# Unordered adds within an expert, a first expert that begins without sums, and a first projection that waits for its weights alone

## The chip, the cores and the metric

The kernel runs on one core of a Trainium2 chip. A core has five engines with an instruction queue each: TensorE (PE in the profile, with its weight loads as PEld), VectorE (DVE), ScalarE (ACT), GpSimd (POOL) and SyncE (SP, which here only issues transfers). Sixteen DMA engines move data between HBM and the on-chip buffers. The metric is the device time of one execution in microseconds (us), the median of several.

## The reference

Two transformer layers with a layer norm after every residual, on x of 4 batches, 1024 tokens and 256 features, in float32. What matters here, cut and in short form:

```python
x = layernorm(x + window_attention(x))      # 16 heads, window 64, rotary angles
x = layernorm(x + gated_ffn(x))
x = layernorm(x + linear_attention(x))      # 64 random features
x = layernorm(x + block(x))

def block(x):                               # 8 experts, each token to 2 of them
    x = x + causal_attention(layernorm(x)) @ Wproj
    flat = layernorm(x).reshape(4096, 256)
    gates = softmax(flat @ Wgate)
    top_inds = top_k(gates, 2)
    pos = cumsum(mask, axis=0) * mask - 1           # place of a token within its expert
    keep = (pos < 1024) & mask                      # capacity 1024 per expert
    exp_in[e, pos] = flat[token]                    # (8, 1024, 256)
    hmid = gelu(exp_in @ W1 + b1)                   # 256 -> 1024
    exp_out = hmid @ W2 + b2                        # 1024 -> 256
    moe[token] += exp_out[e, pos] * gate            # scatter-add
    return x + moe
```

## The kernel before, in words

**Two stages.** `attend_and_pass_on` (to about 1345 us of the span) does everything up to the routing of the tokens, for the four batches, whose stages are laid into one another. `experts` does the eight experts and the last layer norm.

**What sets the order in the first stage.** A planner (class `Plan`) describes each small step as an operation with an engine, an estimated cost and the steps it needs, and lists them greedily into one fixed program for each engine. The engines then run their programs in order and wait on semaphores. Where the planner sees TensorE idle, it puts dummy matmuls (L828) ahead of an operation. The routing of a batch is described in `describe_route` (L475): "index" finds each token's two experts, "position" (TensorE, L866 to L869) counts the tokens ahead of it in its expert, "gates" (L1333 to L1339) works out its two weights, "spot" (L1347 to L1358) its slot numbers, and "place" (L1362 on) the entries which GpSimd scatters into the table of slots in HBM ("scatter", L623), beside the tokens' rows ("put", L630). "spot" and "gates" may come in either order, and "place" needs both.

**The start.** `set_up` has SP load, one after the other, the window attention's weights `wqkv0` and the table of angles `cossin` (L2319); both count on one semaphore, `first_weights`. TensorE's first projection (L948) waits for both, as does DVE's first rotation (L1381), which alone reads the angles. The projected queries and keys of each head group go by way of HBM into the layout that the scores need (SP's loads L778, and L785 for the maxima, `b_mrow`).

**Constants.** Other weights and constants ("later", `load_later`, L641) are issued by SP among these loads. The last of them writes zeros into 128 rows of HBM behind the 4096 rows of `x4_dram` (in the trace `before_last_norm`): a slot that no token takes points at these spare rows. Further copies of zeros take them as their source.

**The experts.** Each expert has 1024 slots, held as two banks of 512 columns. For experts 0 to 6 the products go by a scheme of seven instead of eight block products (`hidden` for the first layer, `values` for the second), which needs sums of the inputs (`x_sums` on DVE, L2067 to L2070), of the weights, and of results. `begin(n)`, `middle(n)` and `end(n)` issue the seven products of one pair of 128 hidden features. The bank `a` takes x11 first; ACT keeps a copy of it (`keep_first`, L1959) before x21 is added to it. Expert 7 (`FINAL`) is done in eight plain products, in pieces (`LAST_PIECES`), its outputs at L1915.

**The adds.** The outputs of a tile of 128 slots (`ye`) are weighted by ACT (L1981; for the last expert by DVE, L2180 to L2183) and added to the tokens' rows by an indirect, accumulating DMA which GpSimd issues (`add_rows`, L1743), tiles 4 to 7 before 0 to 3. Each add waits until all before it have landed:

```python
def add_rows(e, t, column, before):
    if before:
        pool.wait_ge(s.summed, 16 * before)
```

DVE waits on the same semaphore before it writes `ye` anew (L2164, L2170, L2179), and SP waits for all 64 adds (L1709) before it reads the rows for the last layer norm.

## Time and profile before

| what | value |
|---|---|
| median of 3 runs | 1819.02 us (1818.78 to 1819.64) |
| profiled execution | 1819.52 us |
| its span | 1817.4 us |
| mean granted TensorE clock | 0.974 |
| PE busy | 1693.4 us (93%) |
| DVE busy | 1216.3 us (67%) |
| ACT busy | 926.3 us (51%) |
| POOL busy | 871.7 us (48%) |
| adds L1743 on POOL | 64, 1596 ns mean; 274.0 us of POOL's idling before them |

The span reaches from the first to the last instruction of the profile; the execution's own time has some 2 us around it. Busy time is summed over the whole span. "Idle before" is the time that an engine stood before an instruction, with what ended it. The granted clock is a share of TensorE's full speed: 1.0 is 2.4 GHz and 0.5 is 1.2 GHz.

### The profile page before, as it was taken

What the parts mean: (1) busy time and instruction counts of PE and PEld (TensorE: products, weight loads), DVE (VectorE), ACT (ScalarE), POOL (GpSimd) and SP (SyncE); (2) the same over time, 40 slices, a digit from 0 to 9 for tenths busy, and PEclk for the clock granted to TensorE, in tenths of its full rate; (3) what the DMA queues carried; (4) which work ended last, traced back from release to release, by engine and by line L of the source; (5) the groups of instructions that cost most, each with busy time, mean ns of one, the idle gap of its engine ahead of it and who ended that gap; (6) DMA issues with size and microseconds to landing.
All of it is one profiled execution on the core that took longest, in us unless ns stands there. A gap on an engine that the chain in (4) does not pass through costs nothing.

```text
span 1817.4 us, 36028 instructions
## 1 busy us (share of the span) xinstructions
PE 1693.4 (93%) x12015; PEld 1124.9 (62%) x12015; DVE 1216.3 (67%) x2638; ACT 926.3 (51%) x1961; POOL 871.7 (48%) x1323
## 2 busy tenths in 40 slices
PE   7899998999999999999999999999869999999990
PEld 5666765665567656555765655554456777777770
DVE  4557677868657787774779767788447666666504
ACT  2455463656665355566555656666623444333323
POOL 3674664532458674234858524337352433333233
PEclk9999999999999899999999999999989999999995
DMA  4925247042154403205540412341221433333126
GB/s 134 178 72 70 37 107 141 4 69 78 41 78 78 93 14 52 61 32 72 95 72 6 53 43 56 41 96 27 72 94 61 93 90 90 90 90 67 22 29 196
DMA packets 106065, 131.40 MB, mean 72 GB/s; under 512 B 15882, under 2 KB 77467, under 8 KB 105744
## 3 DMA queue, kind: packets, MB, share of 16 engines
q1 hardware_dynamic: 91552, 117.70, 30.4%
q0 software_dynamic: 14336, 11.41, 4.6%
q8 instruction: 103, 1.69, 0.4%
q14 instruction: 74, 0.61, 0.2%
HBM read 53.96 MB, written 38.01 MB: 51 GB/s over the span
## 4 chain that ended last, share of the span: by engine, by line
PE 68%; DVE 11%; issue 5%; DMA 4%; ACT 4%; POOL 4%; SPq 1%; DVEq 0%; POOLq 0%; ACTq 0%
PE b_psum L1789 19%; PE b_psum L734 8%; PE b_psum L1009 8%; PE b_psum L995 7%; PE b_psum L948 7%; PE b_psum L982 6%; DMA before_last_norm<-b_ye,b_ids 3%; DVE b_mneg L1398 2%; PE b_psum L745 2%; DVE b_mhalf L1398 2%; PE b_psum L975 2%; ACT b_probs L1134 2%; PE b_psum L740 2%; PE b_psum L978 1%; PE b_psum L1017 1%
## 5 line engine op out<-in xcount | busy, mean ns | idle before, releaser
L1134 ACT ACTIVATE b_probs<-b_psum 128x512 f32<-128x512 f32 (+3 forms) x896 | 417.8, 544 | 182.9 <-PE b_psum L995 181.2
L1398 DVE TENSOR_REDUCE b_mneg<-b_psum 128x2 f32<-128x384 f32 (+5 forms) x608 | 332.0, 591 | 85.7 <-PE b_psum L982 84.6
L1497 POOL TENSOR_SCALAR_AFFINE_SELECT b_probs<-b_probs 128x512 f32<-128x512 f32 (+1 forms) x400 | 240.0, 612 | 285.5 <-ACT b_probs L1134 274.8
L982 PE MATMUL b_psum<-b_qk 96*128 96x192 bf16 (+4 forms) x1280 | 293.4, 295 | 3.2 <-DVE b_mneg L1398 1.1
L995 PE MATMUL b_psum<-b_qk 99*128 99x192 bf16 (+5 forms) x1344 | 262.6, 290 | 10.8 <-DMA b_qk<-b_mrow 5.3
L1743 POOL DMA_INDIRECT before_last_norm<-b_ye,b_ids x64 | 102.1, 1596 | 274.0 <-DMA before_last_norm<-b_ye,b_ids 152.1
L1009 PE MATMUL b_psum<-b_probs,b_v 128*32 128x192 f32 (+4 forms) x2688 | 198.0, 415 | 3.9 <-POOL b_probs L1497 3.0
L982 PEld LDWEIGHTS b_psum<-b_qk 96*128 96x128 bf16 x1280 | 123.4, 99 | 94.5 <-issue 25.8
L1398 DVE TENSOR_REDUCE b_mhalf<-b_psum 128x1 f32<-128x512 f32 x256 | 165.0, 680 | 14.7 <-PE b_psum L982 14.3
L1513 POOL TENSOR_TENSOR b_rot<-b_product 128x128 f32<-128x128 f32 x256 | 113.3, 476 | 124.8 <-PE b_psum L967 53.8
L995 PEld LDWEIGHTS b_psum<-b_qk 99*128 99x128 bf16 x1344 | 113.2, 98 | 91.9 <-issue 22.3
L1381 DVE TENSOR_TENSOR b_product<-b_psum,b_cossin 128x512 f32<-128x512 f32 x128 | 87.7, 687 | 58.2 <-PE b_psum L948 52.4
L1009 PEld LDWEIGHTS b_psum<-b_probs,b_v 128*32 128x32 f32 x2688 | 68.8, 109 | 92.8 <-issue 66.5
L948 PE MATMUL b_psum<-b_wqkv,b_xt 128*128 128x384 f32 x320 | 117.4, 495 | 0.5 <-ACT b_xt L1040 0.3
L978 PE MATMUL b_psum<-b_causal_q,b_id 128*128 128x128 bf16 (+2 forms) x352 | 86.8, 247 | 3.6 <-DVE b_mneg L1398 1.9
L1519 POOL TENSOR_TENSOR b_split<-b_rest,b_split 128x512 bf16<-128x512 f32 x64 | 74.4, 1163 | 29.8 <-ACT b_split L1153 29.4
L975 PE MATMUL b_psum<-b_mask_q,b_id 128*128 128x384 bf16 (+1 forms) x256 | 83.3, 328 | 5.5 <-DMA b_qk<-b_split 3.6
L1981 ACT ACTIVATE b_ye<-b_ye,b_slot_gates 128x256 f32<-128x256 f32 x56 | 23.8, 496 | 121.2 <-DVE b_ye L2167 121.2
L630 POOL DMA_INDIRECT slot_rows<-b_y,b_write_at x64 | 64.6, 1009 | 27.5 <-issue 16.7
L1141 ACT ACTIVATE b_v<-b_psum 128x128 f32<-128x128 f32 x128 | 34.9, 278 | 82.9 <-DVE b_product L1381 82.8
L948 PEld LDWEIGHTS b_psum<-b_wqkv,b_xt 128*128 128x128 f32 x320 | 57.6, 191 | 29.2 <-issue 1.4
L623 POOL DMA_INDIRECT slots<-b_entry,b_write_at x64 | 63.8, 998 | 19.5 <-issue 16.8
(289 smaller groups left out, 3301.3 us busy)
## 6 DMA issues: line engine op xcount, KB each, us to landing
b_qk<-b_split SPq DMA_DIRECT2D x372, 128.0 KB, 5.3
slot_rows<-before_last_norm SPq DMA_DIRECT2D x32, 256.0 KB, 3.8
b_qk<-in_W SPq DMA_DIRECT2D x8, 1024.0 KB, 7.3
b_xg<-slot_rows SPq DMA_DIRECT2D x16, 512.0 KB, 9.5
b_w<-in_W SPq DMA_DIRECT2D x8, 1024.0 KB, 7.9
before_last_norm<-b_early SPq DMA_DIRECT2D x4, 1024.0 KB, 4.4
b_o<-before_last_norm SPq DMA_DIRECT2D x4, 1024.0 KB, 6.0
before_last_norm<-b_o SPq DMA_DIRECT2D x4, 1024.0 KB, 4.5
```

The lines of the kernel that those rows point to most:

```text
L734: ins = pe.matmul(out[:, D * t:D * t + D], lhs[:, c, P * (2 * k + t):P * (2 * k + t + 1)], rhs[:, c, :], start=(c == 0), stop=(c == NC - 1))
L948: ins = pe.matmul(u.psum[:, plan.bank[x], 0:384].rearrange("p (a g y) -> p a g y", a=3, g=2), x_rows[:, c, P * t:P * t + P], (u.wqkv0 if n ...
L975: pe.matmul(out, u.id16[:, :], u.mask_q[:, :, WQ - (e - a):WQ], start=True, stop=True, skip_group_check=True)
L978: pe.matmul(out[:, :, P * t - a:P * t - a + P], u.id16[:, :], u.causal_q[:, :].unsqueeze(1).broadcast_to([P, len(heads), P]), start=True, ...
L982: ins = pe.matmul(out[:, i, :], q[0:KS, h, P * t:P * t + P], q[0:KS, HG + h, a:e], start=not last, stop=True, skip_group_check=True)
L995: ins = pe.matmul(out[:, i, :], q[0:KM, HG + h, P * t:P * t + P], q[0:KM, h, a:e], start=True, stop=True, skip_group_check=True)
L1009: ins = pe.matmul(sums_of(g, h2)[32 * h:32 * h + 32, a - BANK * h2:e - BANK * h2], u.v[:, g % 4, t, (HD + 1) * h:(HD + 1) * h + 32], probs ...
L1134: act.activation(probs_of((g, h2, t), a, e)[:, heads[0]:heads[-1] + 1, :], bank, ACT.Exp, scale=SCALE).then_inc(s.exp_done, 1)
L1398: dve.tensor_reduce(out, in_bank(("max",) + x[1:], heads, e - a), AX.X, ALU.max, negate=True).then_inc(s.max_read, 1)
L1497: ins = pool.affine_select(out=block, in_=block, pattern=[[0, HG], [1 if ahead else -1, z - y]], compare_op=ALU.is_ge, fill=none, base=y - ...
L1513: ins = pool.tensor_tensor(out[:, :, :, HALF * y:HALF * y + HALF], straight[:, :, :, HALF * y:HALF * y + HALF], crossed[:, :, :, HALF * (1 ...
L1789: return pe.matmul(out, weights, x, start=first, stop=True, skip_group_check=True)
```

## The change

- The adds of one expert no longer wait for each other. The first add of an expert waits until all of the expert before have landed. Two semaphores count them, one for tiles 4 to 7 and one for tiles 0 to 3. So that no two empty slots of an expert point at the same row, there are 1024 spare rows instead of 128, and the write of zeros grows from 128 KB to 1 MB (in pieces of 1 KB).
- In the first expert TensorE begins with the four products of x11 and x21 for the first two n (`without_sums`), which need no sums, and then goes on in the order of before without them. ACT keeps both first banks at the start.
- The first projection waits for `wqkv0` alone; DVE's first rotation waits for `cossin`.
- In the planner's description "gates" follows "spot".

```diff
             add(("position", r, b), "PE", 1.2 * size, ("index", r, b))
-            add(("gates", r, b), "DVE", 0.7 + 0.45 * size, ("gexp", r, b), ("index", r, b))
             add(("spot", r, b), "DVE", 1.1 + 0.4 * size, ("position", r, b), ("index", r, b),
                 *[self.known(kind, TOPK - 1, NT - 1, b - 1) for kind in ("put", "scatter") if not r])
+            add(("gates", r, b), "DVE", 0.7 + 0.45 * size, ("gexp", r, b), ("spot", r, b))
             add(("place", r, b), "DVE", 0.9 + 0.4 * size, ("spot", r, b), ("gates", r, b))
...
-        sp.dma_start(x4_dram[N:N + P, :], a["spare_rows"]).then_inc(later, 16)
+        sp.dma_start(x4_dram[N:N + CAP, :].rearrange("(n p) d -> p n d", p=P),
+                     a["spare_rows"].unsqueeze(1).broadcast_to([P, CT, D])).then_inc(later, 16)
...
                     if t == 0 and not g:
-                        pe.wait_ge(first_weights, 32)
+                        pe.wait_ge(first_weights, 16)
...
                     if not n:
-                        dve.wait_ge(first_weights, 32)
+                        dve.wait_ge(angles_in, 16)
...
-        "c_empty": np.repeat(np.stack([N + np.arange(P), 0 * np.arange(P)], 1).reshape(1, 2 * P), E_ * CT, 0).astype(np.uint32),
+        "c_empty": np.tile(np.stack([N + np.arange(CAP), 0 * np.arange(CAP)], 1).reshape(CT, 2 * P), (E_, 1)).astype(np.uint32),
...
-            def add_rows(e, t, column, before):
-
-                if before:
-                    pool.wait_ge(s.summed, 16 * before)
+            def wait_for_expert(e):
+
+                for added in s.summed_high, s.summed_low:
+                    pool.wait_ge(added, 16 * (e + 1) * CT // 2)
+
+            def add_rows(t, column):
+
                 pool.indirect_dma_start(
                     out=x4_dram, out_offset=bass.IndirectOffsetOnAxis(ap=u.ids[:, column:column + 1], axis=0),
-                    in_=u.ye[:, t, :], in_offset=None, bounds_check=N + P - 1, oob_is_err=True,
-                    compute_op=ALU.add).then_inc(s.summed, 16)
+                    in_=u.ye[:, t, :], in_offset=None, bounds_check=N + CAP - 1, oob_is_err=True,
+                    compute_op=ALU.add).then_inc(s.summed_high if t >= CT // 2 else s.summed_low, 16)
...
                     pool.wait_ge(s.y_done, CT * e + n + 1)
-                    add_rows(e, t, CT * e + t, CT * e + n)
+                    if e and not n:
+                        wait_for_expert(e - 1)
+                    add_rows(t, CT * e + t)
             for piece, tiles in enumerate(LAST_PIECES):
                 pool.wait_ge(s.y_last, piece + 1)
+                if not piece:
+                    wait_for_expert(FINAL - 1)
                 for t in tiles:
-                    add_rows(FINAL, t, CT * FINAL + t, CT * FINAL + t)
+                    add_rows(t, CT * FINAL + t)
...
+                def without_sums():
+
+                    for n in range(2):
+                        multiply(banks(n)[0], w[:, 0, P * n:P * n + P], x11, True).then_inc(s.a_ready, 1)
+                    pe.wait_ge(s.taken, 2)
+                    for n in range(2):
+                        pe.wait_ge(s.s1_done, n + 1)
+                        multiply(banks(n)[0], w[:, 1, P * n:P * n + P], x21, False).then_inc(s.a_ready, 1)
...
                     if m >= 2:
                         pe.wait_ge(s.h11_done, m - 1)
-                    if n == 1 and e:
-                        pe.wait_ge(s.y12_done, e)
-                    multiply(a, w[:, 0, some], x11, True).then_inc(s.a_ready, 1)
+                        if n == 1 and e:
+                            pe.wait_ge(s.y12_done, e)
+                        multiply(a, w[:, 0, some], x11, True).then_inc(s.a_ready, 1)
...
+                if not e:
+                    without_sums()
                 begin(0)
...
                 for n in range(HF):
-                    keep_first(HF * e + n)
+                    if not e and not n:
+                        keep_first(0)
+                        keep_first(1)
+                    if e or n >= 2:
+                        keep_first(HF * e + n)
...
                 if e:
-                    dve.wait_ge(s.summed, 16 * (CT * (e - 1) + 4))
+                    dve.wait_ge(s.summed_high, 16 * e * CT // 2)
...
-            for n in ("wqkv0", "cossin"):
-                sp.dma_start(made[n][:], a[n]).then_inc(first_weights, 16)
+            sp.dma_start(u.wqkv0[:, :, :, :], a["wqkv0"]).then_inc(first_weights, 16)
+            sp.dma_start(u.cossin[:, :, :, :], a["cossin"]).then_inc(angles_in, 16)
```

Two pieces of the engines' programs show what moves. First TensorE at the start of the first expert: `b_xgt` is the turned input (x11 and its like), `b_x_sums` its sums, `b_qk` the weights and `b_w_sums` theirs. Before:

```order
L1783 MATMUL b_psum<-b_id,b_xg 128x128 x16
L1789 MATMUL b_psum<-b_xgt,b_qk 128x512
L1789 MATMUL b_psum<-b_x_sums,b_w_sums 128x512 x2
L1789 MATMUL b_psum<-b_xgt,b_qk 128x512 x3
L1789 MATMUL b_psum<-b_x_sums,b_w_sums 128x512
L1789 MATMUL b_psum<-b_x_sums,b_qk 128x512
L1789 MATMUL b_psum<-b_xgt,b_w_sums 128x512
L1789 MATMUL b_psum<-b_x_sums,b_w_sums 128x512
L1789 MATMUL b_psum<-b_xgt,b_qk 128x512 x3
```

and now:

```order
L1792 MATMUL b_psum<-b_id,b_xg 128x128 x16
L1798 MATMUL b_psum<-b_xgt,b_qk 128x512 x4
L1798 MATMUL b_psum<-b_x_sums,b_w_sums 128x512 x2
L1798 MATMUL b_psum<-b_xgt,b_qk 128x512
L1798 MATMUL b_psum<-b_x_sums,b_w_sums 128x512
L1798 MATMUL b_psum<-b_x_sums,b_qk 128x512
L1798 MATMUL b_psum<-b_xgt,b_w_sums 128x512
L1798 MATMUL b_psum<-b_x_sums,b_w_sums 128x512
L1798 MATMUL b_psum<-b_xgt,b_qk 128x512 x2
```

Four products on unsummed inputs now stand ahead of the first that reads sums, where there was one; the three that moved up are gone from the places behind.

Second DVE at the routing of the first batch: `b_gsum` and `b_gate` belong to "gates", `b_kvm_mt<-b_am,b_psum` to `b_write_at` to "spot", which reads TensorE's positions, and L1398 (L1399 now) are the maxima of the causal attention's scores. Before:

```order
L1422 TENSOR_TENSOR b_o<-b_psum,b_rden 128x4x64
L1333 TENSOR_REDUCE b_gsum<-b_am 128x8
L1334 RECIPROCAL b_gsum<-b_gsum 128x8
L1336 TENSOR_TENSOR b_kvm_mt<-b_am 128x64 x2
L1338 TENSOR_REDUCE b_gate<-b_kvm_mt 128x16
L1339 TENSOR_TENSOR b_gate<-b_gate,b_gsum 128x16
L1347 TENSOR_TENSOR b_kvm_mt<-b_am,b_psum 128x64 x2
L1349 TENSOR_REDUCE b_place<-b_kvm_mt 128x16
L1350 TENSOR_SCALAR b_keep<-b_place 128x16
```

and now:

```order
L1423 TENSOR_TENSOR b_o<-b_psum,b_rden 128x4x64
L1348 TENSOR_TENSOR b_kvm_mt<-b_am,b_psum 128x64 x2
L1350 TENSOR_REDUCE b_place<-b_kvm_mt 128x16
L1351 TENSOR_SCALAR b_keep<-b_place 128x16
L1352 TENSOR_SCALAR b_place<-b_place 128x16
L1353 SCALAR_TENSOR_TENSOR b_place<-b_expert,b_place 128x16
L1354 TENSOR_SCALAR b_keep<-b_keep 128x16
L1359 TENSOR_TENSOR b_write_at<-b_place,b_keep 128x16
L1399 TENSOR_REDUCE b_mneg<-b_psum 128x4
L1334 TENSOR_REDUCE b_gsum<-b_am 128x8
```

The five rows of "gates", which stood between the last division (`b_o`) and "spot", now begin behind "spot" and behind one row of maxima.

## Rows read from the trace of the kernel before

**Rows 1.** Page, part 4: the chain that ended last, share of the span by line

```profile
PE b_psum L1789 19%; PE b_psum L734 8%; PE b_psum L1009 8%; PE b_psum L995 7%; PE b_psum L948 7%; PE b_psum L982 6%; DMA before_last_norm<-b_ye,b_ids 3%; DVE b_mneg L1398 2%; PE b_psum L745 2%; DVE b_mhalf L1398 2%; PE b_psum L975 2%; ACT b_probs L1134 2%; PE b_psum L740 2%; PE b_psum L978 1%; PE b_psum L1017 1%
```

**Rows 2.** Chain in order of time, the last add: start us, us, what

```profile
1784.03 0.70 issue
1784.73 3.56 DMA before_last_norm<-b_ye,b_ids
```

**Rows 3.** Timeline of the tail: start, us, engine, line, operation, [idle before <-releaser]

```profile
1716.21 1.55 POOL L1743 DMA_INDIRECT before_last_norm<-b_ye,b_ids  x1 [13.81 <-ACT b_ye L1981]
...
1742.88 0.69 DVE L2180 TENSOR_TENSOR b_ye<-b_psum,b_qk 128x512 f32<-128x512 f32 x1 [22.27 <-DMA before_last_norm<-b_ye,b_ids]
...
1768.71 7.17 PE L1915 MATMUL b_psum<-b_w,b_hid 128*128 128x256 f32 x32 [0.56 <-ACT b_hid L1952]
...
1776.38 0.56 DVE L2183 TENSOR_SCALAR b_ye<-b_ye,b_slot_gates 128x256 f32<-128x256 f32 x1
```

**Rows 4.** Timeline of the first expert's beginning, PE, ACT and DVE

```profile
1359.08 1.08 PE L1789 MATMUL b_psum<-b_xgt,b_qk 128*128 128x512 f32 x2
...
1360.19 0.60 ACT L1959 ACTIVATE b_s<-b_psum 128x512 f32<-128x512 f32 x1
...
1362.18 0.69 DVE L2070 TENSOR_TENSOR b_x_sums<-b_xgt,b_x_sums 128x512 f32<-128x512 f32 x1
...
1362.93 3.50 PE L1789 MATMUL b_psum<-b_x_sums,b_w_sums 128*128 128x512 f32 x4 [2.77 <-DVE b_x_sums L2070]
...
1366.26 2.74 PE L1789 MATMUL b_psum<-b_xgt,b_qk 128*128 128x512 f32 x6
...
1372.27 2.74 PE L1789 MATMUL b_psum<-b_xgt,b_qk 128*128 128x512 f32 x6
```

**Rows 5.** Windows: stretch, busy PE PEld DVE ACT POOL, granted clock, DMA share, GB/s

```profile
1359.00:1360.20 1.20, 1.15 (x4) 0.32 (x2) 0.07 (x1) 1.03 (x3) 0.90 (x2) 0.92 0.94 325
...
1364.00:1366.00 2.00, 2.00 (x4) 0.95 (x3) 0.70 (x2) 0.00 (x0) 1.67 (x2) 0.50 1.04 343
```

**Rows 6.** Timeline of the start, SP's issues (SPq) and PE

```profile
4.17 0.43 SPq L2319 DMA_DIRECT2D b_wqkv<-in_wqkv  x1
...
12.04 8.24 PE L948 MATMUL b_psum<-b_wqkv,b_xa 128*128 128x384 f32 x16 [2.05 <-DMA b_cossin<-in_cossin]
...
20.55 2.75 PE L948 MATMUL b_psum<-b_wqkv,b_xa 128*128 128x384 f32 x8
...
24.39 25.32 SPq L778 DMA_DIRECT2D b_qk<-b_split  x36
```

**Rows 7.** Landing of the transfer L2319 that was issued at 4.17

```profile
DMA to landing us min/median/max: 6.5/6.5/6.5
```

**Rows 8.** Timeline around the spare rows, SP and PE

```profile
63.71 0.59 SPq L653 DMA_DIRECT2D before_last_norm<-in_spare_rows  x1
...
65.09 9.65 SPq L778 DMA_DIRECT2D b_qk<-b_split  x14
...
80.63 0.27 PE L975 MATMUL b_psum<-b_mask_q,b_id 128*128 128x256 bf16 x1
```

**Rows 9.** Landing of loads L778 issued at 72.8 to 73.5, and at 27.6 to 28.9

```profile
DMA to landing us min/median/max: 7.1/7.1/7.1
...
DMA to landing us min/median/max: 2.5/2.7/3.1
```

**Rows 10.** Windows behind the spare rows and in the other copies of zeros

```profile
66.00:69.50 3.50, 3.46 (x34) 2.46 (x32) 2.52 (x6) 3.40 (x11) 3.36 (x6) 1.00 0.66 179
...
109.50:112.00 2.50, 2.50 (x32) 1.71 (x34) 1.40 (x3) 1.33 (x4) 0.35 (x2) 1.00 0.96 295
```

**Rows 11.** Timeline of DVE in the first batch's routing

```profile
607.07 0.21 DVE L1333 TENSOR_REDUCE b_gsum<-b_am 128x8 f32<-128x64 f32 x1
...
609.25 0.35 DVE L1347 TENSOR_TENSOR b_kvm_mt<-b_am,b_psum 128x64 f32<-128x64 f32 x2 [0.97 <-PE b_psum L869]
```

**Rows 12.** Window behind the first batch's routing

```profile
610.00:630.00 20.00, 17.78 (x148) 12.22 (x146) 18.45 (x50) 7.96 (x19) 14.95 (x21) 0.91 0.41 88
```

More of the change, by code:

```diff
@@ L652, in load_later, with attend_and_pass_on @@
     else:
-        sp.dma_start(x4_dram[N:N + P, :], a["spare_rows"]).then_inc(later, 16)
-def attend_and_pass_on(nc, u, s, moe, sources, cleared, x_dram, w1_dram, w2_dram, b1_dram, b2_dram, first_weights, later, early_in, slots_gathered, rows_put, slots_dram, z_slots, x4_dram):
+        sp.dma_start(x4_dram[N:N + CAP, :].rearrange("(n p) d -> p n d", p=P),
+                     a["spare_rows"].unsqueeze(1).broadcast_to([P, CT, D])).then_inc(later, 16)
+def attend_and_pass_on(nc, u, s, moe, sources, cleared, x_dram, w1_dram, w2_dram, b1_dram, b2_dram, first_weights, angles_in, later, early_in, slots_gathered, rows_put, slots_dram, z_slots, x4_dram):
     plan = Plan(ORDER)
@@ L1737, in weight_sums @@
                 pool.tensor_tensor(t4, b21, t2, ALU.subtract).then_inc(s.w2_sums, 1)
-            def add_rows(e, t, column, before):
-                if before:
-                    pool.wait_ge(s.summed, 16 * before)
+            def wait_for_expert(e):
+                for added in s.summed_high, s.summed_low:
+                    pool.wait_ge(added, 16 * (e + 1) * CT // 2)
+            def add_rows(t, column):
                 pool.indirect_dma_start(
                     out=x4_dram, out_offset=bass.IndirectOffsetOnAxis(ap=u.ids[:, column:column + 1], axis=0),
-                    in_=u.ye[:, t, :], in_offset=None, bounds_check=N + P - 1, oob_is_err=True,
-                    compute_op=ALU.add).then_inc(s.summed, 16)
+                    in_=u.ye[:, t, :], in_offset=None, bounds_check=N + CAP - 1, oob_is_err=True,
+                    compute_op=ALU.add).then_inc(s.summed_high if t >= CT // 2 else s.summed_low, 16)
             weight_sums(0)
@@ L1823, in middle @@
                     multiply(c, s1[:, some], t1, True).then_inc(s.c_ready, 1)
-                    pe.wait_ge(s.s1_done, m + 1)
-                    multiply(a, w[:, 1, some], x21, False).then_inc(s.a_ready, 1)
+                    if m >= 2:
+                        pe.wait_ge(s.s1_done, m + 1)
+                        multiply(a, w[:, 1, some], x21, False).then_inc(s.a_ready, 1)
                     pe.wait_ge(s.u2_done, m + 1)
@@ L1954, in keep_first @@
             def keep_first(m):
-                act.wait_ge(s.a_ready, 2 * m + 1)
+                act.wait_ge(s.a_ready, 2 * m + 1 if m >= 2 else m + 1)
                 if m >= 2:
@@ L1962, in gelu11 @@
                 m = HF * e + n
-                act.wait_ge(s.a_ready, 2 * m + 2)
+                act.wait_ge(s.a_ready, 2 * m + 2 if m >= 2 else m + 3)
                 gelu(u.hid[:, n, 0:BANK], u.psum[:, 3 * (m % 2), :], e, n).then_inc(s.h11_done, 1)
@@ L2169, in _ @@
                 if e:
-                    dve.wait_ge(s.summed, 16 * CT * e)
+                    dve.wait_ge(s.summed_low, 16 * e * CT // 2)
                 dve.tensor_tensor(u.ye[:, 0:4, 0:P], ya, low, ALU.add).then_inc(s.y11_done, 1)
@@ L2290, in layer_buffers, with set_up @@
     u["norms"] = [norm_rows(parts(u["stats"][:, :])), routing]
-def set_up(nc, ctx, made, a, first_weights, cleared, early_in):
+def set_up(nc, ctx, made, a, first_weights, angles_in, cleared, early_in):
     u = named(made)
@@ L2363, in two_layers @@
     z_slots = nc.dram_tensor("slot_rows", (E_ * CAP, D), F32, kind="Internal").ap()
-    x4_dram = nc.dram_tensor("before_last_norm", (N + P, D), F32, kind="Internal").ap()
+    x4_dram = nc.dram_tensor("before_last_norm", (N + CAP, D), F32, kind="Internal").ap()
     with ExitStack() as ctx:
@@ L2380, in two_layers @@
             first_weights = ctx.enter_context(nc.semaphore("first_weights_in"))
+            angles_in = ctx.enter_context(nc.semaphore("angles_in"))
             cleared = ctx.enter_context(nc.semaphore("gate_weights_cleared"))
-            set_up(nc, ctx, made, a, first_weights, cleared, early_in)
+            set_up(nc, ctx, made, a, first_weights, angles_in, cleared, early_in)
             u = named(made)
-            attend_and_pass_on(nc, u, rounds, moe, a, cleared, a["x"], a["W1"], a["W2"], a["b1"], a["b2"], first_weights, later, early_in, slots_gathered, rows_put, slots_dram, z_slots, x4_dram)
+            attend_and_pass_on(nc, u, rounds, moe, a, cleared, a["x"], a["W1"], a["W2"], a["b1"], a["b2"], first_weights, angles_in, later, early_in, slots_gathered, rows_put, slots_dram, z_slots, x4_dram)
         with ExitStack() as layer:
```

6 lines of the change are left out of this document (3 added, 3 removed).

## The prediction

> **What bounds the kernel now.** I read the chain that ended last first, by line, since it says which of the kernel's stages pay for what they wait [rows 1]. TensorE (PE) lines fill it, L1789 (the products of the experts' first layer) alone 19%; one transfer stands among them, the adds into `before_last_norm`, with 3%. So a change pays here where PE stands still, or in the tail that no PE work covers. Second came the end of the chain in order of time [rows 2]: the last add starts 0.70 us after the one before it has landed, and lands 3.56 us later. Third, the timeline of the last 75 us shows how far the adds lag behind the products [rows 3]. Fourth, the timelines of the first expert, the start, the constants' loads and the first routing, with the granted clock of the stretches. The sum is made against the profiled execution, which took 1819.52 us (span 1817.4 and 2.1 around it); the median of the runs is 1819.02, 0.50 less.
>
> **The adds: 7.1 us less.** The sixteen adds of the last two experts run on GpSimd's queue from 1716.21 to the start of the last at 1784.73 [rows 2, 3]: 68.5 us over 15 steps, 4.57 each, of which 1.55 is GpSimd's own instruction and the rest waiting for the one before. The last lands at 1784.73 + 3.56 = 1788.29; from there to the end of the span, 29.1 us, nothing changes (the rows are read back, normalized and written out). PE ends its last product at 1768.71 + 7.17 = 1775.88 and VectorE (DVE) its last scaling at 1776.38 + 0.56 = 1776.94 [rows 3]. That is what is late next. Without a wait between the adds of one expert the last add starts 0.70 after it (the issue step as before) and lands 3.56 later, at 1781.20: 1788.29 − 1781.20 = 7.1. The waits that stay cost nothing: the first add of the last expert waits for all of the expert before it, and even eight adds that really moved one by one at 3.56 from 1716.21 would be through by 1744.7; DVE's idle stretch of 22.27 us before 1742.88, which ended with an add [rows 3], becomes a wait for PE. Were all sixteen served one by one at 3.56, the last would end at 1773.2, or, after the last scaling, at the same 1781.20. GpSimd's own part, 1.55, is under the 4.57 of a step, so its queue empties between pieces. In the experts before, no PE wait ends on an add in the chain, so I take nothing there. Lower bound: nothing, if the adds go on at 4.57 whatever the wait (a rival below).
>
> **The first expert: 3.8 us less.** Before, PE makes one product from data as loaded at 1359.08, then stands 2.77 us for DVE's four sums (the last 1362.18 + 0.69 = 1362.87) and begins the next at 1362.93 [rows 4]. The four matmul instructions from there take 3.50 us, with a granted clock of 0.50 in 1364 to 1366 [rows 4, 5]; from 1366.26 the pitch is (1372.27 − 1366.26) / 14 = 0.43 per instruction, 0.86 per product of two. So the product that opens the third block, four instructions after 1372.27, begins at 1373.99. After: four products fill the gap. The first starts at 1359.08, the second at 1359.94; the third waits for ScalarE (ACT) to keep the first bank, 1360.19 + 0.60 = 1360.79 [rows 4], and the fourth ends near 1362.6. Then the same products follow at 1362.93 less the three that are already done: eight to the same point, 8 × 0.86 = 6.88, so 1369.8, and 0.4 for two short waits on DVE's sums of 0.69 each: 1370.2. Gain 3.8. That supposes full speed throughout. If PE comes out of the four products at half speed, as it came out of the wait, four instructions cost twice 0.43: 1.7 more, gain 2.1. If DVE's sums after the products set the pace instead, nothing is left: bounds 0 and 3.8. I take 3.8, because the granted clock was 0.92 while PE ran its first product (1359.0 to 1360.2) and 0.50 only after it had stood [rows 5]. From there to 1776 PE works without a gap of weight, so the gain reaches the end.
>
> The Trainium skill ("TensorE: Matmul & The Clock Gate", Part 1: The HAM clock gate) says that the throttled clock is the default, that activity lifts it and idling brings it back. The rows agree: 0.92 before the 2.77 us of idling, 0.50 after [rows 4, 5]. By that rule the closed gap keeps the clock and the gain is 3.8; without it 2.1. The same section calls the phase free-running, which would let this term differ between executions; no run here shows that.
>
> **The start: 1.3 us less.** PE waited 2.05 us for the table of angles, to 12.04; the weights were issued at 4.17 and landed 6.5 us later, at 10.67 [rows 6, 7]. With 0.1 after the landing PE starts at 10.75, 1.3 earlier. DVE needs the angles after four instructions, at 10.75 + 2.75 = 13.5, when they have been there since 12.0. The first sixteen instructions took 8.24 us, where eight at full speed take 2.75 [rows 6]: so eight ran at twice 0.344 and the clock rose near 17.5. If it rises at that same moment, 9.8 instructions run slowly, the rest ends at 19.6 instead of 20.28, and the gain is 0.65; if it rises earlier by as much again as PE starts earlier (the idling before is shorter), six run slowly and the gain is 2.0. I take the middle, 1.3. It passes on, since the first load of keys follows at 24.39 and SyncE (SP) then issues 36 in 25.32 us without a break [rows 6].
>
> **The spare rows: 1.7 us lost.** The zeros written at 63.71 grow from 128 KB to 1 MB, on SP's queue ahead of fourteen loads of keys from 65.09 [rows 8]. The other copy of zeros before (109.5 to 112) moved 295 GB/s at a share of 0.96 [rows 10], so 0.92 MB more takes 3.1 us. In 66 to 69.5 the transfers are busy for 0.66 of the time [rows 10], which leaves 1.2 us free: the queue behind is 2.0 late. SP issues the loads 0.69 apart; the twelfth goes out near 72.7 and takes 7.1 to land, at 79.8, and PE takes up its group at 80.63 [rows 8, 9]. That is 0.8 of slack at most: about 1.3 lost if the free share is used, and 3.1 − 0.65 = 2.45 if it isn't. Bounds: 0, if the pieces interleave with the loads, and 3.5, if the 1 KB pieces go slower than those zeros. I take 1.7, nearer to the row of the free share.
>
> The Trainium skill ("DMA: Bandwidth & Descriptors", Queues, rings and completion order) says that each DMA engine consumes the descriptors of SP's row in ring order, which speaks against this change: what is queued behind the larger write waits for it. The trace agrees so far: behind the small copies a load took 7.1 us to land, on empty rings 2.7 [rows 9]. By that rule alone this term would be 2.45 and the sum 0.75 smaller.
>
> **The routing: 0.8 us lost.** In each batch's routing the gate weights now come after the slots. In the first batch they stood where DVE waited for PE's positions: 607.07 to 608.3, and still 0.97 us of idling before 609.25 [rows 11]. Now DVE waits 2.2 there and does the 1.2 us later, when it is busy 18.45 of 20 us [rows 12] and PE waits for its maxima. At most 1.2 is lost; times the busy share 0.92, less what slack is left, 0.8. In the other batches the positions are there before DVE asks, so the order costs 0, and the last, where the chain runs through the slots, could gain up to 1.2; I take 0 for these. The planner also lists PE's and ACT's work around these places in a slightly other order, with four more filler rows on PE; I take 0 for that, between 1.2 won and (the rival) 4.5 lost per place.
>
> **Sum.** 7.1 + 3.8 + 1.3 − 1.7 − 0.8 = 9.7. 1819.52 − 9.7 = 1809.8, and at the median 1809.3.
>
> **Rivals.**
> - The small terms go against me: spare rows 3.5, the start 0.65, the first expert at half speed 2.1: 7.1 + 2.1 + 0.65 − 3.5 − 0.8 = 5.55, so 1813.5. For it: the queue behind the zeros has under 1 us of slack. Against: the rows allow each half-way.
> - They go with me: the start 2.0, spare rows 0.5, the routing +1.0 with the last batch: 7.1 + 3.8 + 2.0 − 0.5 + 1.0 = 13.4, so 1805.6.
> - Slower: the new order leaves PE standing at the routings, long enough that it comes out at half speed. Price of such a place, from the first expert: 2.77 standing and 1.7 slow, 4.5. Three places take back 13.4 (1822.7, just past the bound below), four 18 (1827.3). It decides from 2.4 us a place on, where the 9.7 is gone. For it: DVE waits there already [rows 11]. Against: the listing fills PE's row with dummy products (L828) at these places.
> - The change doesn't do what it says: the adds go on one by one at 4.57, because the transfer and not the wait holds them. Then the tail's 7.1 is gone: 1816.4. For it: all go through one queue. Against: of 4.57 us GpSimd works 1.55, and the wait is what ended its idling.
>
> **How the numbers follow.** Forecast 0.62 (its own range 1806.5 to 1812), against me 0.17, with me 0.14, slower 0.04, adds one by one 0.03. The range of 8 in 10 takes the forecast and most of the next two, widened by what the planner's order may do either way: 1804.5 to 1813.3. About 0.2% (3.6 us) is what a measurement of this kernel can tell from no change: below 1815.4 is faster. The first three cases lie there, 0.93; I give 0.92, as slips in several terms together could come near. Adds one by one is within it, and half of the three-place case: 0.04 same and 0.04 slower with what may come that I don't see.
>
> **What would show it.** The tail: adds 1.6 to 2 us apart within a piece, and the last landing 4.3 us after DVE's last scaling, with PE's end moved by the other terms. The first expert: no idle stretch over 0.4 us on PE between its transposes and the next expert, and a granted clock of 1.0 there. The start: PE's first projection near 10.75, without a wait for angles. The spare rows: PE's group near 80 late against its start by 1 to 2.5 us more than before. The routing: DVE waiting about 2 us before the slots. I am wrong if the last add still ends 10 us or more after PE, or if a wait of PE at a routing grows past 2 us.

## The result, and the profile after

The changed kernel took 1807.76 us in the median of 3 (1804.40 to 1808.68), against 1819.02: ratio 0.9932, 95% interval 0.9908 to 0.9956, which is 12.4 us less (8.0 to 16.7). The forecast was 1809.3. The profiled execution took 1807.76 (span 1805.9), 11.8 less than the one of before. I set the start of each TensorE (PE) instruction against the same instruction of before; this is PE's lead in that pair of profiled executions:

| behind which part | PE's lead, us |
|---|---|
| the start (turn of the first rows, near 20) | 0.8 |
| the first loads (68 to 76) | 1.2 |
| the loads behind the spare rows (92 to 120) | 2.8 |
| ahead of the first routing (560 to 590) | 0.5 |
| behind the first routing (690 to 900) | 2.5 |
| behind the second (1000 to 1180) | 2.7 |
| behind the third (1250 to 1280) | 3.0 |
| ahead of the first expert (1356) | 2.3 |
| where its third block opens (1374 of before) | 5.3 |
| from 1390 to the last product | 4.3 |
| the last add has landed | 11.4 |

The steps between these rows are not all the edit's: between 282 and 292 the lead falls by 2.0, where the granted clock was 0.67 (280 to 290) against 1.00 in the execution of before, and the last section shows such a stretch where the execution of before is the slower one.

The tail did what was forecast. The chain of waits of after, in order of time (start, us, what):

```profile
1771.60 0.44 DVE b_ye L2205
1772.06 0.37 DVE b_ye L2208
1772.48 0.70 issue
1773.18 3.70 DMA before_last_norm<-b_ye,b_ids
1776.89 3.94 DMA b_hid<-before_last_norm
```

The last add now follows VectorE (DVE), not the add before it [rows 2]. It lands at 1776.88, 4.45 after DVE's last scaling (1772.43); before, 11.4 after it (1788.29 against 1776.94). GpSimd's (POOL) timeline of after shows the adds of a piece going out one behind the other:

```profile
1740.07 1.55 POOL L1748 DMA_INDIRECT before_last_norm<-b_ye,b_ids  x1 [12.04 <-DVE b_ye L2208]
1741.93 1.56 POOL L1748 DMA_INDIRECT before_last_norm<-b_ye,b_ids  x1 [0.30 <-issue]
...
1769.72 1.55 POOL L1748 DMA_INDIRECT before_last_norm<-b_ye,b_ids  x1 [4.86 <-DVE b_ye L2208]
1773.18 1.55 POOL L1748 DMA_INDIRECT before_last_norm<-b_ye,b_ids  x1 [1.91 <-DVE b_ye L2208]
```

Two adds of a piece start 1.86 us apart (1.55 and 0.30), where it was 4.57 in the mean, and between pieces POOL waits for DVE.

In the first expert PE no longer stands for the sums [rows 4], but its timeline of after has something new:

```profile
1356.82 4.64 PE L1798 MATMUL b_psum<-b_xgt,b_qk 128*128 128x512 f32 x8
1361.30 1.88 PE L1798 MATMUL b_psum<-b_x_sums,b_w_sums 128*128 128x512 f32 x4
...
1377.28 1.13 PE L1798 MATMUL b_psum<-b_x_sums,b_qk 128*128 128x512 f32 x2 [0.74 <-DVE b_u L2110]
```

The four products without sums take 4.48 us to the next one, not the 3.85 forecast (1359.08 to 1362.93), and near 1377 PE waits 0.74 for DVE, for an operation that stands behind DVE's two sums in its program. The reason stands on DVE and POOL at that time:

```profile
1373.13 1.27 POOL L1738 TENSOR_TENSOR b_qk<-b_qk 128x512 f32<-128x512 f32 x1
1373.29 1.66 DVE L2134 TENSOR_TENSOR b_h_sums<-b_hid 128x512 f32<-128x512 f32 x1
...
1374.48 1.59 POOL L1739 TENSOR_TENSOR b_w_sums<-b_qk,b_w_sums 128x512 f32<-128x512 f32 x1
1374.99 1.64 DVE L2136 TENSOR_TENSOR b_h_sums<-b_h_sums,b_hid 128x512 f32<-128x512 f32 x1
```

These are DVE's sums of the hidden values and POOL's sums of the second layer's weights. In the kernel before, the same four did not meet:

```profile
1375.40 1.27 POOL L1736 TENSOR_TENSOR b_qk<-b_qk 128x512 f32<-128x512 f32 x1
1376.75 1.27 POOL L1737 TENSOR_TENSOR b_w_sums<-b_qk,b_w_sums 128x512 f32<-128x512 f32 x1
...
1378.62 0.68 DVE L2109 TENSOR_TENSOR b_h_sums<-b_hid 128x512 f32<-128x512 f32 x1
1379.34 0.69 DVE L2111 TENSOR_TENSOR b_h_sums<-b_h_sums,b_hid 128x512 f32<-128x512 f32 x1
```

POOL was through at 1378.02 and DVE began at 1378.62. The faster first expert moved DVE's sums by 5.3 us and POOL's by 2.3 only (POOL works through its scatters first), so they now overlap: 0.97 more on each of DVE's two, and 1.0 of PE's lead is gone. (They can also meet without that order: in the profile of the adds alone DVE's first sum took 1.45, and PE lost nothing.)

### The profile page after: what moved, and what is told of

It is laid out like the page before. It is cut to its first block and busy times, and to the rows that moved or that the text cites. A ratio compares the mean times of both kernels' runs of the same rounds, so it can differ in the third digit from the quotient of the medians.

```text
span 1805.9 us, 35990 instructions
## 1 busy us (share of the span) xinstructions
PE 1695.8 (94%) x12021; PEld 1128.6 (62%) x12021; DVE 1216.5 (67%) x2638; ACT 924.9 (51%) x1961; POOL 870.2 (48%) x1323
## 3 DMA queue, kind: packets, MB, share of 16 engines
q0 software_dynamic: 14336, 11.41, 4.5%
## 5 line engine op out<-in xcount | busy, mean ns | idle before, releaser
L1399 DVE TENSOR_REDUCE b_mneg<-b_psum 128x2 f32<-128x384 f32 (+5 forms) x608 | 332.2, 592 | 82.1 <-PE b_psum L983 81.1
L1399 DVE TENSOR_REDUCE b_mhalf<-b_psum 128x1 f32<-128x512 f32 x256 | 165.2, 682 | 13.9 <-PE b_psum L983 13.5
L630 POOL DMA_INDIRECT slot_rows<-b_y,b_write_at x64 | 65.6, 1024 | 25.8 <-issue 16.0
```

Source lines behind the costliest of these rows:

```text
L1399: dve.tensor_reduce(out, in_bank(("max",) + x[1:], heads, e - a), AX.X, ALU.max, negate=True).then_inc(s.max_read, 1)
```

## The experiments

Four kernels hold one part of the change each, on the kernel before. Then come four on the changed kernel, and four more, three on the changed kernel and one on the kernel before. Each group ran on one chip beside the kernel before; where it was repeated most (29 executions) its own spread was 1815.70 to 1824.19.

| kernel | median us (lowest, highest; count) | ratio to before, interval | us less |
|---|---|---|---|
| adds alone | 1811.55 (1810.40, 1812.84; 6) | 0.9956 (0.9940 to 0.9973) | 8.0 (4.9 to 10.9) |
| first expert alone | 1816.58 (1814.79, 1818.73; 12) | 0.9984 (0.9974 to 0.9994) | 2.9 (1.1 to 4.7) |
| start alone | 1817.43 (1813.11, 1820.69; 12) | 0.9986 (0.9975 to 0.9997) | 2.5 (0.5 to 4.6) |
| routing order alone | 1819.76 (1816.67, 1821.75; 12) | 0.9998 (0.9988 to 1.0009) | 0.4 (-1.6 to 2.2) |
| *before, beside these four* | 1820.00 (1815.70, 1824.19; 29) | | |
| changed kernel again | 1805.32 (1802.22, 1809.88; 6) | 0.9912 (0.9897 to 0.9927) | 16.0 (13.3 to 18.8) |
| spare rows late | 1803.93 (1800.44, 1805.86; 4) | 0.9899 (0.9884 to 0.9914) | |
| weight sums early | 1804.06 (1800.98, 1807.81; 5) | 0.9913 (0.9900 to 0.9926) | |
| dummies ahead of the first expert | 1805.35 (1802.65, 1811.12; 6) | 0.9919 (0.9903 to 0.9934) | |
| *before, beside these four* | 1821.27 (1818.29, 1824.28; 11) | | |
| late rows and early sums | 1804.22 (1801.64, 1806.79; 5) | 0.9929 (0.9916 to 0.9942) | |
| the same, old routing order | 1806.38 (1803.46, 1809.43; 6) | 0.9937 (0.9924 to 0.9949) | |
| the same as the first of these, and dummies | 1805.10 (1800.98, 1810.70; 5) | 0.9927 (0.9914 to 0.9940) | |
| larger write of zeros alone | 1818.75 (1812.02, 1822.29; 11) | 0.9996 (0.9985 to 1.0006) | 0.7 (-1.1 to 2.7) |
| *before, beside these four* | 1818.18 (1815.95, 1822.76; 17) | | |

The four parts multiply to 0.9924, which lies in both intervals of the changed kernel.

**Adds alone** (the diff of `add_rows`, `c_empty`, the spare rows and the waits for `summed`, as above; nothing else).

> The kernel before with the adds alone: unordered within an expert, with 1024 spare rows and the larger write of zeros. My theory: in the profile of the changed kernel the last add landed 11.4 us earlier and TensorE's last product ended 4.3 us earlier, so the tail is worth 7.1, and the larger write of zeros cost nothing on TensorE (its rows behind it kept their lead). Then this kernel is 7.1 us shorter, 1811.9, and the last add lands 4.4 us after DVE's last scaling. Rival, the prediction's: the zeros cost 1.7, so 5.4 shorter, 1813.6.

The median, 1811.55, is the first theory's, but the interval (4.9 to 10.9 less) holds the rival's 5.4 as well, so the times don't decide. The trace tells the tail by itself: PE's last products lead before by 1.01, the last add's landing by 7.97 (1780.32 against 1788.29). So the tail is worth 7.0 here too. The other half of the first theory, that the zeros cost PE nothing, failed in this profile: PE waited 1.33 and 1.45 for loads behind them (lines below), and its lead went from 1.2 at 80 to -1.8 at 92. From 590 to 690 it then won 4.5, at a granted clock of 0.98 there against 0.91 (last section).

**First expert alone** (`without_sums`, `begin`, `middle`, `keep_first` as above).

> The kernel before with the first expert's order alone. My theory: the product that opens the third block begins 3.1 to 3.8 us earlier against the first product (by whether the first products run at a granted clock of 0.5 or 1.0), but 1.0 of it is given back before 1390, because DVE's sums of the hidden values (68 to 69 hundredths of a us each before) now run while GpSimd sums the second layer's weights and take 1.65 each: 2.1 to 2.8 shorter, 1816.2 to 1816.9. Rival: nothing is given back in a kernel with this part alone, and all 3.8 arrive: 1815.2.

2.9 less, near the first theory's 2.1 to 2.8, and 3.8 is in the interval too. In the profile PE's lead grew by 3.4 over the first expert (1.91 to 5.33). The give-back is smaller than I thought: DVE's sums took 0.83 and 1.64 here, and PE's lead fell from 5.51 to 5.33, by 0.2 and not by 1.0.

```profile
1373.11 0.83 DVE L2125 TENSOR_TENSOR b_h_sums<-b_hid 128x512 f32<-128x512 f32 x1
1373.98 1.64 DVE L2127 TENSOR_TENSOR b_h_sums<-b_h_sums,b_hid 128x512 f32<-128x512 f32 x1
```

```profile
1373.48 1.60 POOL L1736 TENSOR_TENSOR b_qk<-b_qk 128x512 f32<-128x512 f32 x1
1375.15 1.60 POOL L1737 TENSOR_TENSOR b_w_sums<-b_qk,b_w_sums 128x512 f32<-128x512 f32 x1
```

The two sums took 1.93 more than before in the changed kernel's first profile and 1.10 more here, and PE lost 1.01 and 0.18: in both, what goes beyond 0.92. So there was some 0.9 of slack between DVE's sums and PE, and only the rest was paid.

**Start alone** (the two waits and the two loads at the start).

> The kernel before with the first projection waiting for its weights alone. My theory: TensorE's first projection begins 1.0 us earlier and its lead is 1.2 after the first group of loads, and it stays: 1.2 shorter, 1817.8. Rival: the granted clock falls at other places than before because everything is shifted, each stretch worth up to 1.7 us of TensorE time, and these move the time by as much as the edit does, either way: between 1816 and 1820, with rounds that differ by over 1.5 us from each other.

2.5 less, with the 1.2 inside the interval, and executions 7.6 apart: the rival's spread on top of a gain. In its profile PE's lead is 2.0 behind the start and after the first loads. How a start can give more than 1.2 is shown by the changed kernel's second profile, in the next section.

**Routing order alone** ("gates" behind "spot").

> The kernel before with the gate weights listed behind the slots alone. The prediction: 0.8 us longer, 1819.8, lost at the first batch's routing. What the changed kernel's profile suggests: 0.2 lost at the first routing, 0.1 and 0.3 won at the second and third, so no change: 1818.8. Rival (the slower case of the prediction): 4.5 us lost at a routing.

No change that can be measured, and no wait of 4.5: in its profile PE's longest wait between 600 and 690 is 2.29, and the three kernels above, with the old order, have the same one (2.29 to 2.30).

**The changed kernel again.**

> The changed kernel once more, with more rounds, as the base of the next three. Theory: the granted clock falls to 0.5 at places that differ between executions of one and the same kernel, so single executions lie up to 4 us apart; the median of more of them against the kernel before: 0.9932 plus or minus 0.001, and the profile has stretches of half clock at other times than the first profile (133, 283, 601, 625, 642, 946 us and so on), while the tail's 4.4 us from DVE's last scaling to the last add's landing is the same. Rival: the executions agree within 0.3%, and the half-clock stretches stand at the same places.

The theory held on the tail (DVE's last scaling ends at 1770.81, the add lands at 1775.25: 4.4). The spread, 7.7 us from lowest to highest, is wider than either had it (4 us, and 0.3% or 5.4 us). The half-clock stretches are in part at the same places: both profiles have one within 2 us of 317, 600, 641, 946 and 1290, while those at 133, 283 and 625 are missing and others stand at 77 and 923. The ratio came out lower than the theory's 0.9932 plus or minus 0.001, at 0.9912, which is 16.0 us less.

**Spare rows late.**

```diff
-        sp.dma_start(x4_dram[N:N + CAP, :].rearrange("(n p) d -> p n d", p=P),
-                     a["spare_rows"].unsqueeze(1).broadcast_to([P, CT, D])).then_inc(later, 16)
+        sp.dma_start(x4_dram[N:N + P, :], a["spare_rows"]).then_inc(later, 16)
...
+                    if b == ZERO_PIECES - 1:
+                        sp.dma_start(x4_dram[N + P:N + CAP, :].rearrange("(n p) d -> p n d", p=P),
+                                     x4_dram[N:N + P, :].unsqueeze(1).broadcast_to([P, CT - 1, D])).then_inc(s.zeros, 16)
```

> The changed kernel, with only 128 of the spare rows written at the old place, and the other 896 behind the last other copy of zeros (near 300 us). My theory: in the changed kernel and in the one with the adds alone TensorE waits 0.97 and 1.33 us for the first group's loads near 80.7, where it did not before, and its lead of 1.2 over the kernel before is 0.1 there. With the zeros moved, these waits are gone, the loads behind 64 us land in time, and TensorE keeps its lead: 1.1 to 2.0 shorter than the changed kernel. Rival: the waits stay, since the transfers are the limit from 62 to 81 us with either write (share above 1.0 in most windows of the kernel before as well): no change.

The wait is gone from the trace. (The moved write goes out at 452 us, not near 300.) PE takes up the same group of after, of the adds alone, and of this kernel:

```profile
80.54 0.27 PE L976 MATMUL b_psum<-b_mask_q,b_id 128*128 128x256 bf16 x1 [0.97 <-DMA b_qk<-b_split]
```

```profile
80.93 0.27 PE L976 MATMUL b_psum<-b_mask_q,b_id 128*128 128x256 bf16 x1 [1.33 <-DMA b_qk<-b_split]
...
82.77 1.44 PE L996 MATMUL b_psum<-b_qk 99*128 99x192 bf16 x8 [1.45 <-DMA b_qk<-b_mrow]
```

```profile
77.02 0.37 PE L978 MATMUL b_psum<-b_mask_q,b_id 128*128 128x256 bf16 x1
```

Over all profiles: with the 1 MB write there, PE waited for this group's loads in four of six (0.97, 1.33, 2.00, 0.71, and twice not at all; 0.84 in the mean); with 128 KB, in none of eight. But the rival has a part of it: with 128 KB PE waited for the next loads, the maxima, in six of the eight (0.34 to 1.24), as in the routing order alone:

```profile
81.48 0.94 PE L995 MATMUL b_psum<-b_qk 99*128 99x192 bf16 x8 [1.24 <-DMA b_qk<-b_mrow]
```

Both waits together are 1.3 in the mean with 1 MB (0 to 2.8) and 0.6 with 128 KB (0 to 1.2), and PE's lead from 80 to 92 changes by 0.2 and 0.0 in the mean, so most of a wait for the keys takes the place of another. In the times the gain of this edit (1.4 between the medians) can't be told from none: the intervals overlap.

**Larger write of zeros alone** (the load and the size of `x4_dram`).

> The kernel before with the larger write of zeros alone (the empty slots still point at the first 128 rows, and the adds wait for each other). My theory: TensorE waits for the first loads near 81 us in some executions and not in others, 1.15 us in the mean, and may fall to half clock behind it: 0 to 2.8 longer, 1.2 in the median. The prediction's term: 1.7 longer. Rival: no change, the transfers being the limit with either write.

No loss in the times (0.7 less, -1.1 to 2.7), though its profile has the wait (0.71 us, and 1.10 for the maxima). The wait is shown, its price in the median is not.

**Weight sums early.**

```diff
-            weight_sums(0)
+            for k in range(TOPK):
+                for t in range(NT):
+                    scatter_entry(pool, u, k, t, slots_dram, slots_gathered)
+                    if k == 1 and t == 0:
+                        weight_sums(0)
```

> The changed kernel, with GpSimd's sums of the first expert's second weights made after nine of its sixteen scatters instead of behind all. My theory: DVE's sums of the hidden values near 1373 took 1.66 and 1.64 us because GpSimd's weight sums ran beside them (before the change: 0.69 each, GpSimd was through just ahead of them). With the weight sums through by then, they take 0.69, TensorE's idling of 0.74 before its product at 1377 goes, and TensorE's lead over the kernel before is 1.0 larger behind 1390 than now. In the times that is 1.0, at the edge of what can be told. Rival: DVE's sums stay at 1.65, since they read what ACT writes at the same time.

The mechanism is shown in the trace. POOL's sums end at 1361.56, and DVE's sums take nearly what they took before the change:

```profile
1367.40 0.68 DVE L2135 TENSOR_TENSOR b_h_sums<-b_hid 128x512 f32<-128x512 f32 x1
1368.12 0.73 DVE L2137 TENSOR_TENSOR b_h_sums<-b_h_sums,b_hid 128x512 f32<-128x512 f32 x1
```

The rival is out. PE's lead stays at 11.22 from the third block on, with nothing given back (the 11.22 itself is this execution's: 7.6 of it stands ahead of the first expert). Over the first expert (1356 to 1390) the lead grows by 3.6, 3.6 and 3.6 in the three executions with early sums and no dummies, and by 3.4, 2.1, 3.4 and 3.4 in the four without early sums or dummies. Read at the place itself, the overlap cost 0.2 in three of these four and 1.0 in the changed kernel's first profile. The times (0.9913 against 0.9912) can't show so little.

**Dummies ahead of the first expert** (`WARM = 38` instead of 14).

> The changed kernel, with 38 dummy matmuls instead of 14 ahead of the first expert's transposes (5.8 us more of TensorE work in a stretch in which it stands 7.3 us). My theory: the first expert's term stayed at 3.1 instead of 3.8 because the granted clock was 0.5 in its transposes and first products; kept busy, TensorE does the sixteen transposes in 1.9 us instead of 3.7 and the first products at full speed: 2.5 to 3.4 shorter. Rival: the clock is not decided there, and the time stays within 1 us.

The theory's time failed: 0.9919 against 0.9912. The transposes took 1.09 per eight, twice, instead of 3.67 for all, but PE then waited for the second half of the gathered rows and for DVE's sums:

```profile
1350.46 1.09 PE L1792 MATMUL b_psum<-b_id,b_xg 128*128 128x128 f32 x8 [1.22 <-DMA b_xg<-slot_rows]
1351.92 1.09 PE L1792 MATMUL b_psum<-b_id,b_xg 128*128 128x128 f32 x8 [0.37 <-DMA b_xg<-slot_rows]
1352.84 3.80 PE L1798 MATMUL b_psum<-b_xgt,b_qk 128*128 128x512 f32 x8
1356.90 1.98 PE L1798 MATMUL b_psum<-b_x_sums,b_w_sums 128*128 128x512 f32 x4 [0.25 <-DVE b_x_sums L2095]
```

From the first transpose to 1390 PE's lead grew by 4.5 in both profiles with the dummies, against 3.4 to 3.6 in six of the seven without them: some 0.9 is left of the 2.5 to 3.4 that the theory had, and the times don't show it.

**The last three.**

> The changed kernel with both edits that the profiles bore out: 896 of the spare rows written behind the other zeros, and GpSimd's weight sums after nine scatters. Theory: no wait of TensorE for loads near 80 (0 to 2.8 us in the executions with the 1 MB write there, 1.15 in the mean of five), and no slow sums near 1373 (0.2 to 1.0): 1 to 2 shorter than the changed kernel, whose median was 1805.3 in the last comparison, ratio to the kernel before 0.990. Rival: both are within the spread of single executions and nothing is seen in the times: 0.9912 as for the changed kernel.

> As the one above, with the gate weights listed ahead of the slots again, as before. Compared over the profiles with and without the new order, TensorE's lead changes by +0.9 (lost) over the first batch's routing, +0.7 over the second, -0.3 over the third and about -1.3 (won) over the last: nothing in sum. So the same as the one above, within 1 us. Rival, the prediction's: the new order costs 0.8, so this one is 0.8 shorter.

> As the first of these four, with the 38 dummy matmuls ahead of the first expert too. The dummies alone showed transposes of 1.1 us instead of 3.7 and no gain in the median (1805.35 against 1805.32). Theory: what they save is given back to the wait for the gathered rows, so this is the same as the first of the four within 1 us. Rival: their 1.7 to 2.5 us arrive, and a single unlucky set of executions hid them: 2 shorter.

None of the three can be told from the changed kernel, nor from each other. For the first of them both forecasts of the ratio missed: 0.9929 (0.9916 to 0.9942) leaves out the theory's 0.990 and, by little, the rival's 0.9912. The old routing order came out 2.2 above it in the median and the dummies 0.9 above it, with intervals that overlap: neither rival's gain (0.8 and 2) is seen, and neither is ruled out. The one with both edits has the lowest median of its group, 1804.22, against 1807.76 and 1805.32 of the changed kernel on the other two chips; a version that surely beats the changed kernel is not found.

## Why the prediction was right, point by point

**The adds: right, size and reason.** Forecast 7.1; 7.1 in the profile (11.41 less 4.32 of PE's lead) and 7.0 with this part alone. DVE's last scaling is what is late next, as forecast, and the add lands 4.45 behind it where 4.3 was forecast.

**The first expert: the mechanism right, two things off.** Forecast 3.8. It is 3.1 at the point for which it was worked out (5.33 less 2.26), and 2.1 behind 1390. That pair is the poorest: in the other six profiles with this order and no dummies it is 3.6 at that point and 3.4 to 3.6 behind 1390. The first step that was mis-sized is the clock at the beginning. I took full speed from the 0.92 of before [rows 5]. But PE has stood for some 7 us ahead of its transposes, and where the clock rises behind that differs between executions. Windows of after, and of the changed kernel's second profile (columns as in [rows 5]):

```profile
1351.00:1356.00 5.00, 2.65 (x13) 2.65 (x14) 0.00 (x0) 1.42 (x2) 3.88 (x4) 0.50 0.60 201
1356.00:1361.00 5.00, 5.00 (x13) 2.50 (x12) 3.06 (x5) 3.24 (x6) 3.78 (x5) 0.74 0.93 325
```

```profile
1351.00:1356.00 5.00, 2.91 (x14) 2.91 (x15) 0.00 (x0) 1.60 (x3) 3.86 (x4) 0.50 0.65 206
1356.00:1361.00 5.00, 5.00 (x14) 2.28 (x13) 3.32 (x5) 3.38 (x5) 4.00 (x4) 0.91 0.99 337
```

At 0.74 the four products take 4.48, at 0.91 3.85 (1356.56 to 1360.41). Once it has risen it does not fall again, as it did at 1362.9 before. That fall is not in every execution of the old order either: in the profile of the adds alone the first four instructions behind the wait took 1.98, not 3.50, and PE won 1.5 on before over this stretch without the new order. The second thing is a term that I did not have: DVE's sums meet POOL's weight sums, and PE waited 0.74 at 1377, where I had named any idle stretch over 0.4 as a sign against me. I had looked at whether POOL's sums would be in time, not at what runs beside them.

The Trainium skill ("SBUF — State Buffer", Who interferes with whom) has the rule that I missed: a DVE instruction with two inputs from SBUF contends with a GpSimd instruction that reads SBUF, and one with at most one such input, outside the modes that use both of DVE's ports, does not. The trace agrees: 1.66 and 1.64 for the two adds of SBUF tensors, against 0.68 and 0.69 without POOL beside them, while DVE's operations with one input from PSUM in the same stretch kept 0.68 to 0.69. That one waits for the other whole is argued from the ends only: POOL's first is done at 1373.13 + 1.27 = 1374.40 and DVE's 0.55 later, and POOL's second at 1376.07 and DVE's 0.56 later.

**The start: the mechanism right, the size above the middle.** PE began at 11.00, 1.04 earlier, where 1.3 was forecast; it still waits for the weights, and in the nine profiles with this edit it began between 10.51 and 12.71. The middle that I took between the two bounds for the clock was, by these profiles, too low. PE's start of after, and of the changed kernel's second profile:

```profile
11.00 8.46 PE L949 MATMUL b_psum<-b_wqkv,b_xa 128*128 128x384 f32 x16 [1.10 <-DMA b_wqkv<-in_wqkv]
```

```profile
10.51 5.43 PE L949 MATMUL b_psum<-b_wqkv,b_xa 128*128 128x384 f32 x16 [1.07 <-DMA b_wqkv<-in_wqkv]
```

The sixteen instructions take 5.43 when all run at full speed, which the pitch of [rows 6] gives too (16 x 0.344 = 5.5). Over nine profiles with this edit PE's lead behind the start was 2.0 in the mean (-0.15 to 4.34), over the five without it 0.3 (-0.5 to 1.0): a gain of 1.7, and 2.5 (0.5 to 4.6) in the times, which hold the forecast too.

**The spare rows: the mechanism shown, the price too high.** Forecast 1.7 lost, in bounds of 0 to 3.5. PE waited 0.97 for the group that I named, and its lead of 1.2 fell to 0.1 there; in the mean of six it is 0.84, in the times nothing. The step that failed is the slack: in two of six the loads were in time (the sum took 0.65 of slack, where the rows give 80.63 − 79.8 = 0.83). And the price left out that PE waits for the maxima behind this group with the small write as well, 0.6 in the mean of eight. The 2.45 that stood beside the forecast for a queue without free time was passed in one profile of six (2.78, the adds alone). In this pair the execution of before fell to half clock just behind (0.50 from 84 to 86), and the lead of after goes from 0.1 at 80.5 to 2.8 at 92, which has nothing to do with the zeros. The same stretch in before, and in after (columns as in [rows 5]):

```profile
84.00:88.00 4.00, 4.00 (x32) 3.17 (x31) 3.20 (x7) 1.64 (x4) 3.37 (x6) 0.75 1.08 139
```

```profile
84.00:88.00 4.00, 4.00 (x45) 3.29 (x44) 4.00 (x10) 1.94 (x7) 3.57 (x9) 1.00 0.54 97
```

**The routing: right in kind at the first batch, wrong in sum.** DVE's wait for the positions grew as forecast (2.2):

```profile
607.94 0.35 DVE L1348 TENSOR_TENSOR b_kvm_mt<-b_am,b_psum 128x64 f32<-128x64 f32 x2 [2.13 <-PE b_psum L870]
```

Over eight profiles with the new order and six with the old, the change of PE's lead differs by 0.5 (lost) at the first routing, 0.8 (lost) at the second, 0.4 (won) at the third and 1.8 (won) at the last. The third is steady (0.30 to 0.45 in all eight); the others scatter by 2.3 to 4.5 us between executions of one order, so only the sum by the times is safe: 0.4 won, -1.6 to 2.2. I had set the last at 0 and the first at 0.8.

**The sum.** By the times of the four parts it is 8.0 + 2.9 + 2.5 + 0.4 = 13.8, each with an interval of some 2 or 3 us to either side, against 5.4 + 3.8 + 1.3 - 0.8 = 9.7 forecast: the adds with their zeros 2.6 better, the start 1.2, the routing 1.2, the first expert 0.9 worse. The largest term was right and the small ones, each uncertain by its own size, did not turn the sign. The two terms that I counted as losses, 2.5 together, are not seen in the times, so the forecast came out low: on the second chip the changed kernel was 16.0 less (13.3 to 18.8), where my range, taken as a difference, ended at 14.5 (1819.02 − 1804.5). That the first pair of profiles came as near as 11.8 is in part luck: beside the edits' own terms it holds 2.0 won at the first routing, 1.6 won behind the spare rows and 2.0 lost between 282 and 292, which go in the main with the granted clock.

## What to carry to other kernels

Where the last transfers of a kernel wait for each other, only the links behind the last result count: here the chain was 68.5 us long and its removal worth 7.1. When a stage is sped up, look for what ran just behind or just ahead of it on a neighbouring engine: a start that moves by some us can bring two instructions together that never met, and the trace of before shows them only if it is read for what stands beside, not for what is waited for. And a term smaller than the spread of single executions is to be read from the places in several traces; one pair of profiles would here have given the zeros a gain of 1.6.

## What the runs showed of the hardware

- The kernel before is not as steady as its first three runs (0.86 us apart): 29 executions lie 8.5 us apart. The profiles differ in where the granted clock falls to 0.5. Windows from 670 to 682, of before and of the kernel with the first expert alone, which are the same program there:

```profile
670.00:682.00 12.00, 10.32 (x58) 6.01 (x57) 10.58 (x13) 7.60 (x17) 8.37 (x14) 0.86 0.01 1
```

```profile
670.00:682.00 12.00, 11.09 (x72) 7.23 (x73) 9.54 (x17) 10.02 (x21) 8.45 (x14) 1.00 0.01 0
```

  The same work meets a clock of 0.86 in one and 1.00 in the other, and PE does 58 instructions against 72. From 590 to 690 the second gains 4.5 us on the first. Of the kernels with the old order, the adds alone and the start alone gain as much there (4.5), the larger zeros alone 3.3, and the last old-order kernel, on another chip, 0.2. So part of the lead in the table above (2.0 at the first routing, 1.6 behind the spare rows) belongs to the execution, or to the chip, and not to the edit. What decides where the clock falls, no run here settles.
- Adds into rows of HBM that don't wait for each other leave GpSimd 1.86 us apart, and their time to landing is that of adds one by one: 3.8 us in the median of the 64 in both kernels (3.5 to 6.9 now, 3.5 to 8.5 before).
- DVE's additions of two SBUF tensors took 0.82 to 1.66 instead of 0.69, by how far they overlapped with GpSimd's sums, and GpSimd's, where DVE's was already under way, 1.59 to 1.64 instead of 1.27.
